# A constant row in layer 3's attention stage, added to x by GpSimd instead of by products of one row on TensorE

## The chip, the cores and the metric

The kernel runs on one NeuronCore of a Trainium2 chip. The metric is the device time of one execution in microseconds. The engines are TensorE (PE, the matrix products; PEld is its loading of the stationary operand), VectorE (DVE), ScalarE (ACT), GpSimd (POOL) and SyncE (SP), whose queue issues most of the DMAs. They run side by side and wait for one another by semaphores.

## The reference: what is computed

A transformer of four layers works on x, 2 x 1024 tokens of 256 floats. Each layer adds a gated attention stage and a gated mixture of experts to x. The change touches layer 3's attention stage only. There the "attention" is a linear map of the normalized x, and a row that is the same for every token of one batch element:

```
def _L3_xattn_ref(x1, x2, W, b):
    W1 = W[:, :d1]
    W2 = W[:, d1:]
    part1 = jnp.einsum('bld,ed->ble', x1, W1)
    part2 = jnp.einsum('bld,ed->be', x2, W2) / x2.shape[1]
    return part1 + part2[:, None, :] + b
...
x = x + jnp.tanh(g_xattn[3]) * _L3_xattn_ref(_layernorm(x, axis=-1), ctx_1024, L3_xattn_W, L3_xattn_b)
x = x + jnp.tanh(g_ffn[3]) * _L3_ffn_ref(_layernorm(x, axis=-1), ...)
```

`part2 + b` is the constant row (`rowB` in the kernel, one for each of two batch elements), and `tanh(g_xattn[3])` is the gate (`tgx`).

## The kernel before

x stays in SBUF as `X`, 16 tiles of 128 tokens x 256. The attention stages of layers 0, 2 and 3 work on pairs of tiles: `NP` = 8 pairs, four for each batch element. Everything is float32. Each engine has its own program, and the order of the work in it is written out by hand. One float32 product of the code is two MATMUL records in the trace, so a count of x4 there is two products.

In layer 3 each step `s` of the stage does this. VectorE makes the mean and variance of a pair (`stats_a`), GpSimd makes 1/sqrt of the variance (`rstd_a`), and VectorE writes the normalized pair (`norm_a`, semaphore `xn_ready`). TensorE turns the pair by four products with the identity (`turn_x`), and ScalarE copies the result to SBUF (`xT_ready`, line 1143). `part` on TensorE then multiplies it by the weights into one PSUM bank (line 927), and adds the constant row with a product that has one contraction row, ones times `rowB` (line 929). It signals `o_done`. VectorE adds the gated result to X (line 1498, `x_done`), makes the new statistics (`sg_ready`), GpSimd makes the root (`rstd_g`), and VectorE writes the pair normalized for the experts (`norm_g`, semaphore `xr_ready`). One step later TensorE turns that pair (`turn_r`), ScalarE copies it (line 1007, `xg_ready`), and TensorE makes the router's logits (`router`, line 566).

From step 4 on, TensorE also puts the shared expert's products for one tile into each step (`upward`, line 586, and `downward`, line 600), with ScalarE's activation between them (`hidden`, line 1039). After the last pair, the routing and the experts follow.

TensorE's order in a step is: `turn_x(s)`, `upward(s-4)`, `part(s)`, `turn_r(s-1)`, `downward(s-4)`, `router(s-1)`. VectorE's is: `norm_g(s-1)`, `norm_a(s+1)`, `stats_a(s+2)`, one tile of the shared expert, then the addition to X and the statistics of pair s.

SyncE issues, at the layer's start, the loads of x, of nine blocks of weights of 1024 KB, and of a bias table of 1024 KB. After these, on the same queue, it stores each pair that `norm_g` wrote to `xn_rows` in memory. `norm_g` has two buffers, so it waits for a store of two pairs ago:

```
if p > 1:
    v.wait_ge(tg_done, C0[l] + p - 1)
    v.wait_ge(xn_stored[p % 2], 16 * (CU[l] + p // 2))
```

`rowB` is made once, before the first pair, from products of TensorE (line 912) by two operations of VectorE (line 1478). Layer 2 has a similar addition of a constant row on GpSimd already (line 500), to x after half of the attention's result was added.

Of the kernel before, what the change touches and what calls it, by code (L numbers as in the profile page):

```python
# [13 lines left out]
P = 128  # L14
D = 256
DK = D // P
# [30 lines left out]
NP = NT // 2  # L47
NPB = NP // B
# [9 lines left out]
def bass_flamingo_moe_kernel(nc, a, out, xn_tokens, xn_rows, y_rows):  # L58
    with ExitStack() as ctx:
# [9 lines left out]
        X = sb("X", [P, NT, D])  # L69
# [7 lines left out]
        ones = sb("ones", [P, P])  # L77
# [56 lines left out]
        xta = [pair_turned(f0 + 2048), None, None, pair_turned(f3 + 2048)]  # L134
# [34 lines left out]
        W3x = W[:, t3 + 4096:t3 + 5120].rearrange("p (w k n) -> p w k n", w=2, k=DK)  # L169
        rowB = W[:, t3 + 5120:t3 + 5632].rearrange("p (b n) -> p b n", b=B)  # L170
# [25 lines left out]
        ps = [ctx.enter_context(nc.psum_tensor(f"ps{k}", [P, 512], F32)) for k in range(8)]  # L196
# [5 lines left out]
        xn_ready, t_done, xT_ready = sem("xn_ready"), sem("t_done"), sem("xT_ready")  # L202
        xr_ready, tg_done, xg_ready = sem("xr_ready"), sem("tg_done"), sem("xg_ready")
        x_done, x_half, qv_done = sem("x_done"), sem("x_half"), sem("qv_done")
# [23 lines left out]
        mx1, route, simset, gate_in, vready = sem("mx1"), sem("route"), sem("simset"), sem("gate_in"), sem("vready")  # L228
# [7 lines left out]
        class Steps:  # L236
# [4 lines left out]
            def then(self, ins):  # L241
                self.mark(ins)
                self.eng.wait_ge(self.s, self.count)
# [10 lines left out]
        C0 = [0, NP, NP + NT, 2 * NP + NT]  # L254
# [111 lines left out]
        def _(pool):  # L366
# [49 lines left out]
            for l in range(LAYERS):  # L416
                if l == 0 or l == 3:
                    lag = 1 if l == 0 else 0
                    rstd_a(l, 0, 0, 2)
                    rstd_a(l, 1, 2, 2)  # L420
                    for s in range(NP + lag):
                        if s + 2 < NP:
                            rstd_a(l, s + 2, 2 * (s + 2), 2)
                        if s >= lag:
                            rstd_g(l, s - lag, 2 * (s - lag), 2)
# [117 lines left out]
        def _(pe):  # L543
# [26 lines left out]
            for l in range(LAYERS):  # L570
# [34 lines left out]
                if l == 0:  # L605
                    for b in range(B):
                        for s in range(2):
                            for k in range(DK):
                                m = pe.matmul(ps[0][0:KH, (2 * b + s) * M:(2 * b + s + 1) * M],
                                              ctxT[:, k, b, s * KH:(s + 1) * KH], projT[:, k, :],  # L610
                                              start=(k == 0), stop=(k == DK - 1))
                    m.then_inc(set_pe, 1)
                    pe.wait_ge(set_act, 1)
                    for b in range(B):
                        for s in range(2):
                            m = pe.matmul(ps[1 + b][0:M, 0:D + 1], rfk[:, s, b, :], ctxr[:, s, b, :],
                                          start=(s == 0), stop=(s == 1))
# [38 lines left out]
                if l == 1:  # L656
                    pe.wait_ge(xw_in, 16 * 6)
                    for c in range(DK):
                        for k in range(DK):
                            m = pe.matmul(ps[c][:, 0:B * S2], qkvo[:, 1, k, c * P:(c + 1) * P],  # L660
                                          ctxT[:, k, :, :].rearrange("p b s -> p (b s)"),
                                          start=(k == 0), stop=(k == DK - 1))
# [245 lines left out]
                if l == 3:  # L908
                    pe.wait_ge(simset, 3)
                    for b in range(B):  # L910
                        for k in range(DK):
                            m = pe.matmul(ps[6][:, b * D:(b + 1) * D], csum[:, k, b:b + 1].to_broadcast([P, P]),
                                          W3x[:, 1, k, :], start=(k == 0), stop=(k == DK - 1))
                    m.then_inc(set_pe, 1)
                    pe.wait_ge(simset, 4)

                    def turn_x(p):
                        pe.wait_ge(xn_ready, C0[3] + p + 1)
                        wait(pe, xT_ready, C0[3] + p)
                        turn_pair(ps[5], xna[3][:, p % 2, :, :]).then_inc(t_done, 1)  # L920

                    def part(p):
                        pe.wait_ge(xT_ready, C0[3] + p + 1)
                        wait(pe, x_done, 3 * NT + 2 * (p - 1) if p > 1 else 0)
                        for t in range(2):
                            for k in range(DK):
                                pe.matmul(ps[2 + p % 2][:, t * D:(t + 1) * D], xta[3][:, p % 2, k, t, :], W3x[:, 0, k, :],  # L927
                                          start=(k == 0), stop=False)
                            m = pe.matmul(ps[2 + p % 2][:, t * D:(t + 1) * D], ones[0:1, :], rowB[0:1, p // NPB, :], start=False,
                                          stop=True)  # L930
                        m.then_inc(o_done, 1)
                    for s in range(NP + 1):
                        if s < NP:
                            turn_x(s)
                        if s >= 4:
                            upward(s - 4)
                        if s < NP:
                            part(s)
                        if s >= 1:
                            turn_r(3, s - 1)  # L940
                        if s >= 4:
                            downward(s - 4)
                        if s >= 1:
                            router(3, s - 1)
# [222 lines left out]
        def _(v):  # L1167
            for l in range(LAYERS):
                stp = Steps(v, v_step[l])
                then = stp.then  # L1170
# [297 lines left out]
                if l == 3:  # L1468
                    v.wait_ge(d_done, E0[3])
                    for k in range(DK):  # L1470
                        for b in range(B):
                            stp.mark(v.tensor_reduce(csum[:, k, b:b + 1], ctxT[:, k, b, :], AX.X, ALU.add))
                    stp.join()
                    v.wait_ge(xw_in, 16 * 11)
                    v.engine_nop().then_inc(simset, 1)
                    v.wait_ge(set_pe, 6)
                    for b in range(B):
                        stp.mark(v.scalar_tensor_tensor(rowB[:, b, :], ps[6][:, b * D:(b + 1) * D], 1.0 / S2, b3row,
                                                        ALU.mult, ALU.add))
                    stp.join()  # L1480
                    v.engine_nop().then_inc(simset, 1)
                    stats_a(0)
                    stats_a(1)
                    norm_a(0)
                    for s in range(NP + 1):
                        if s >= 1:
                            norm_g(s - 1)
                        if s + 1 < NP:
                            norm_a(s + 1)
                        if s + 2 < NP:  # L1490
                            stats_a(s + 2)
                        if s >= 5:
                            shared_rows(s - 5)
                        if s < NP:
                            v.wait_ge(o_done, NP + NT + s + 1)
                            for t in range(2):
                                i = 2 * s + t
                                v.scalar_tensor_tensor(X[:, i, :], ps[2 + s % 2][:, t * D:(t + 1) * D], tgx, X[:, i, :],
                                                       ALU.mult, ALU.add).then_inc(x_done, 1)
                            v.wait_ge(x_done, 3 * NT + 2 * (s + 1))  # L1500
                            stats_pair(s, MVG, sg_ready)
# [286 lines left out]
```

## Time and profile before

| | |
|---|---|
| median of 3 runs | 1923.09 us (1922.8 to 1932.41) |
| the profiled execution | 1930.92 us, span 1928.9 us |
| mean granted TensorE clock | 0.932 of full speed |
| PE busy | 1755.0 us, 91% of the span |
| PEld busy | 1574.4 us, 82% |
| DVE busy | 848.5 us, 44% |
| POOL busy | 644.0 us, 33% |
| ACT busy | 478.2 us, 25% |
| chain that ended last | PE 86%, DVE 6%, issue 3%, DMA 2%, ACT 2% |

The span runs from the first to the last instruction of the profiled execution, and all positions in the trace are counted from its start. The chain that ended last follows the work back from the last instruction to whatever released each piece. An engine's busy share tells nothing of its own about whether it sets the end. Layer 3's attention stage lies from about 1610 to 1700 us in the span.

### The profile page before, as it was taken

The numbers are of one execution on the slowest core, as the hardware profiler recorded it, in microseconds if no ns is written. First come the engines' busy times: TensorE is split into PE (matmuls) and PEld (weight loads), VectorE is DVE, ScalarE is ACT, GpSimd is POOL, SyncE is SP. The second block draws the span as 40 slices with busy tenths as digits, with TensorE's granted clock in tenths as the row PEclk, the third lists the DMA queues.
The fourth block names the chain that finished last, engine by engine and source line by source line (L and its number), as shares of the span: only waits on it lengthen the run. The fifth ranks groups of instructions, "written<-read, shape, count | busy, mean of one in ns | idle before, by whom it ended". The sixth has DMA issues, their size and how long they took to land.

```text
span 1928.9 us, 31818 instructions
## 1 busy us (share of the span) xinstructions
PE 1755.0 (91%) x11324; PEld 1574.4 (82%) x11324; DVE 848.5 (44%) x1847; ACT 478.2 (25%) x1536; POOL 644.0 (33%) x644
## 2 busy tenths in 40 slices
PE   6999999998899996899996889898999997998994
PEld 4898999998677775799984778897999995788994
DVE  4352222223678875455543343432333333464453
ACT  2421111111555551001101121322233230232331
POOL 2000333333576662244542211001333332103663
PEclk9999999999889996799996898998999996799997
DMA  7050222223600101222228000321222227112446
GB/s 299 23 205 30 62 34 39 38 34 62 255 29 26 31 27 49 55 46 49 50 42 314 1 17 17 159 73 48 34 39 39 34 37 275 46 44 55 70 72 161
DMA packets 73944, 145.63 MB, mean 75 GB/s; under 512 B 9517, under 2 KB 62049, under 8 KB 68929
## 3 DMA queue, kind: packets, MB, share of 16 engines
q0 software_dynamic: 32144, 45.93, 13.8%
q1 hardware_dynamic: 41649, 97.67, 13.4%
q8 instruction: 97, 1.59, 0.3%
q14 instruction: 54, 0.44, 0.1%
HBM read 101.76 MB, written 41.81 MB: 74 GB/s over the span
## 4 chain that ended last, share of the span: by engine, by line
PE 86%; DVE 6%; issue 3%; DMA 2%; ACT 2%; SPq 1%; POOL 0%; POOLq 0%; DVEq 0%; ACTq 0%
PE ps L586 33%; PE ps L600 28%; PE ps L720 3%; PE ps L691 3%; PE ps L967 2%; PE ps L958 2%; PE ps L706 2%; PE ps L551 1%; PE ps L927 1%; PE ps L566 1%; PE ps L756 1%; DVE W L1321 1%; PE ps L870 1%; DVE xn L1290 1%; PE ps L681 1%
## 5 line engine op out<-in xcount | busy, mean ns | idle before, releaser
L600 PE MATMUL ps<-W,misc 128*128 (+1 forms) x2200 | 508.1, 383 | 13.1 <-ACT misc L1039 11.6
L600 PEld LDWEIGHTS ps<-W,misc 128*128 128x128 f32 x2200 | 409.3, 192 | 65.5 <-ACT misc L1039 13.5
L521 POOL DMA_INDIRECT y_rows<-tiles,idx x127 | 210.1, 1655 | 473.7 <-DVE tiles L1659 462.3
L586 PEld LDWEIGHTS ps<-xT,arena 128*128 128x128 f32 x2496 | 293.3, 193 | 16.3 <-issue 12.4
L586 PE MATMUL ps<-xT,arena 128*128 128x128 f32 x2496 | 293.9, 276 | 11.7 <-issue 11.7
L1039 ACT ACTIVATE misc<-ps,b1T 128x128 f32<-128x128 f32 x660 | 182.5, 378 | 467.7 <-PE ps L586 467.6
L507 POOL DMA_INDIRECT tiles<-xn_rows,idx x137 | 137.3, 1002 | 319.0 <-DVEq L1628 200.2
L586 PEld LDWEIGHTS ps<-xT,W 128*128 128x128 f32 x1872 | 224.0, 194 | 7.7 <-issue 3.8
L586 PE MATMUL ps<-xT,W 128*128 128x128 f32 x1872 | 224.7, 277 | 3.1 <-issue 3.1
L1638 DVE COPY arena<-W 128x2048 f32 x78 | 102.9, 1320 | 233.2 <-PE ps L586 224.8
L586 PE MATMUL ps<-arena,W 128*128 128x128 f32 x1280 | 154.5, 279 | 1.4 <-issue 1.4
L586 PEld LDWEIGHTS ps<-arena,W 128*128 128x128 f32 x1280 | 151.0, 195 | 5.0 <-issue 3.9
L1025 ACT ACTIVATE misc<-ps 128x512 f32<-128x512 f32 x110 | 59.7, 595 | 336.1 <-PE ps L586 336.1
L1083 ACT ACTIVATE W<-W,negm 128x154 f32<-128x154 f32 x256 | 104.5, 413 | 5.1 <-DVE negm L1314 5.1
L1633 DVE COPY xT<-ps 128x256 f32<-128x256 f32 x156 | 65.3, 419 | 91.8 <-PE ps L967 91.8
L446 POOL TENSOR_TENSOR W<-W,misc 128x1024 f32<-128x1024 f32 x32 | 70.0, 2187 | 84.5 <-ACT W L1083 83.5
L1638 DVE COPY W<-W 128x2048 f32 (+1 forms) x78 | 76.5, 980 | 25.5 <-issue 25.3
L1659 DVE TENSOR_SCALAR tiles<-ps,gate 128x256 f32<-128x256 f32 x78 | 37.8, 484 | 108.8 <-PE ps L600 105.7
L691 PE MATMUL ps<-W,arena 128*128 128x462 f32 (+1 forms) x192 | 76.3, 536 | 0.3 <-ACT arena L1075 0.3
L600 PE MATMUL ps<-W,X 128*128 x312 | 73.7, 380 | 0.0
L720 PEld LDWEIGHTS ps<-tiles,W 128*128 128x128 f32 x512 | 63.6, 199 | 10.3 <-DVE W L1321 9.8
L720 PE MATMUL ps<-tiles,W 128*128 128x16 f32 x512 | 64.9, 264 | 5.9 <-DVE W L1321 5.9
(274 smaller groups left out, 1991.9 us busy)
## 6 DMA issues: line engine op xcount, KB each, us to landing
W<-in_w SPq DMA_DIRECT2D x18, 2048.0 KB, 18.0
W<-in_w SPq DMA_DIRECT2D x8, 1536.0 KB, 17.8
W<-in_w SPq DMA_DIRECT2D x9, 1024.0 KB, 17.3
y_rows<-X SPq DMA_DIRECT2D x64, 128.0 KB, 1.7
X<-y_rows SPq DMA_DIRECT2D x16, 512.0 KB, 6.4
xn_rows<-W SPq DMA_DIRECT2D x24, 256.0 KB, 2.1
tiles<-xn_rows,idx POOLq DMA_INDIRECT x137, 2.8
y_rows<-zb POOLq DMA_DIRECT2D x1, 2176.0 KB, 11.5
```

The lines of the kernel that those rows point to most:

```text
L446: m = pool.tensor_tensor(dst, PR[:, u, c * HC:(c + 1) * HC, k0:k1], side[:, u, k0:k1].unsqueeze(1).to_broadcast([P, HC, k1 - k0]), ALU.mult)
L507: pool.indirect_dma_start(xsl[u], None, xn_rows[0:ROWS_ALL, :], bass.IndirectOffsetOnAxis(ap=idx[:, j:j + 1].bitcast(U32), axis=0)).then_i ...
L521: pool.indirect_dma_start(y_rows[0:ROWS_ALL, :], bass.IndirectOffsetOnAxis(ap=idx[:, j:j + 1].bitcast(U32), axis=0), ysl[u], None, compute ...
L586: m = pe.matmul(ps[2 * u + c // 4][:, c % 4 * P:(c % 4 + 1) * P], W[:, E * WSIZE[l] + at:E * WSIZE[l] + at + P] if i < ns else w1[l][(i - ...
L600: m = pe.matmul(ps[4 + 2 * bank_set(l, i)][:, 0:D], hT[l][:, i % 2, c * P:(c + 1) * P], W[:, bass.ds(e * WSIZE[l] + (DK * up + c * D), D)] ...
L691: pe.matmul(ps[2 + g][:, 0:n * S2], qT[:, i % 2, c, :], KBD[:, c, i // NTB, 3 * g:3 * g + n, :].rearrange("p h s -> p (h s)"), start=True, ...
L720: m = pe.matmul(ps[7][:, at:at + w], PT[:, g, j * P:(j + 1) * P], Vh[:, b, 0, at:at + w], start=False, stop=False)
L1025: m = act.activation(hT[0][:, h, k * 512:(k + 1) * 512], ps[2 * u + k][:, :], ACT.Silu)
L1039: m = act.activation(hT[l][:, h, c * P:(c + 1) * P], ps[2 * u + c // 4][:, c % 4 * P:(c % 4 + 1) * P], ACT.Relu if l == 2 else ACT.Gelu, b ...
L1083: m = act.activation(PR[:, u, hh, :], PR[:, u, hh, :], ACT.Exp, bias=negm[:, u, hh:hh + 1], accum_out=rs[:, u, hh:hh + 1])
L1633: v.tensor_copy(xT[:, j % 2, :, :].rearrange("p k n -> p (k n)"), ps[5][:, 0:D]).then_inc(exT_ready, 1)
L1638: v.tensor_copy(w1[l][j % 2][:, 0:DK * up], W[:, bass.ds(e * WSIZE[l], DK * up)]).then_inc(w1_ready, 1)
```

## The change

Three edits, all for layer 3.

TensorE's `part` no longer has the product of one row: per pair four products stay and two go.

VectorE multiplies `rowB` by the gate once, before it signals that `rowB` is there (`simset`).

GpSimd adds the gated row to both tiles of a pair in X, 128 x 512 numbers in place, once VectorE has written the pair's normalization (`xn_ready`), since the normalization must read X without the row. It signals `qv_done`, and VectorE waits for that as well before it adds TensorE's result to the same pair.

```
@@ gpsimd, loop over the pairs
                     for s in range(NP + lag):
+                        if l == 3:
+
+                            if s == 0:
+                                pool.wait_ge(simset, 4)
+                            pool.wait_ge(xn_ready, C0[3] + s + 1)
+                            pool.tensor_tensor(X[:, 2 * s:2 * s + 2, :], X[:, 2 * s:2 * s + 2, :],
+                                               rowB[:, s // NPB, :].unsqueeze(1).to_broadcast([P, 2, D]), ALU.add).then_inc(qv_done, 1)
                         if s + 2 < NP:
                             rstd_a(l, s + 2, 2 * (s + 2), 2)
                         if s >= lag:
@@ tensor, part(p)
                         for t in range(2):
                             for k in range(DK):
-                                pe.matmul(ps[2 + p % 2][:, t * D:(t + 1) * D], xta[3][:, p % 2, k, t, :], W3x[:, 0, k, :],
-                                          start=(k == 0), stop=False)
-                            m = pe.matmul(ps[2 + p % 2][:, t * D:(t + 1) * D], ones[0:1, :], rowB[0:1, p // NPB, :], start=False,
-                                          stop=True)
+                                m = pe.matmul(ps[2 + p % 2][:, t * D:(t + 1) * D], xta[3][:, p % 2, k, t, :], W3x[:, 0, k, :],
+                                              start=(k == 0), stop=(k == DK - 1))
                         m.then_inc(o_done, 1)
@@ vector, once
                     stp.join()
+                    then(v.tensor_scalar(rowB, rowB, tgx, None, ALU.mult))
                     v.engine_nop().then_inc(simset, 1)
@@ vector, loop over the pairs
                             v.wait_ge(o_done, NP + NT + s + 1)
+                            v.wait_ge(qv_done, NP + s + 1)
```

TensorE, the first two pairs of layer 3, before. L551 is `turn_pair`, L927 and L929 are `part`; a row is an instruction of the code, x2 two alike.

```order
L551 MATMUL ps<-ident,W 128x128 [waits xT_ready,xn_ready,simset]
L551 MATMUL ps<-ident,W 128x128 x3
L927 MATMUL ps<-W 128x256 [waits xT_ready]
L927 MATMUL ps<-W 128x256
L929 MATMUL ps<-W,ones 128x256
L927 MATMUL ps<-W 128x256 x2
L929 MATMUL ps<-W,ones 128x256
L551 MATMUL ps<-ident,W 128x128 [waits xT_ready,xn_ready]
L551 MATMUL ps<-ident,W 128x128 x3
```

The same place of the changed kernel, whose lines stand 7 further down (L558 is `turn_pair`, L934 is `part`).

```order
L558 MATMUL ps<-ident,W 128x128 [waits xT_ready,xn_ready,simset]
L558 MATMUL ps<-ident,W 128x128 x3
L934 MATMUL ps<-W 128x256 [waits xT_ready]
L934 MATMUL ps<-W 128x256 x3
L558 MATMUL ps<-ident,W 128x128 [waits xT_ready,xn_ready]
L558 MATMUL ps<-ident,W 128x128 x3
```

The two products with `ones` of each pair are gone, and the four others stand in one row. Nothing else on TensorE changed its place.

GpSimd, from the start of layer 3's loop, before. L403 and L404 are `rstd_a`, L413 and L414 are `rstd_g`.

```order
L403 TENSOR_SCALAR VT<-MV 128x2 [waits sa_ready]
L404 TENSOR_TENSOR RSTD<-VT,mhalf 128x2 [waits pool_step]
L403 TENSOR_SCALAR VT<-MV 128x2 [waits sa_ready]
L404 TENSOR_TENSOR RSTD<-VT,mhalf 128x2 [waits pool_step]
L403 TENSOR_SCALAR VT<-MV 128x2 [waits sa_ready]
L404 TENSOR_TENSOR RSTD<-VT,mhalf 128x2 [waits pool_step]
L413 TENSOR_SCALAR VT<-MVG 128x2 [waits sg_ready]
L414 TENSOR_TENSOR RSG<-VT,mhalf 128x2 [waits pool_step]
```

The same place of the changed kernel; L427 is the addition.

```order
L403 TENSOR_SCALAR VT<-MV 128x2 [waits sa_ready]
L404 TENSOR_TENSOR RSTD<-VT,mhalf 128x2 [waits pool_step]
L403 TENSOR_SCALAR VT<-MV 128x2 [waits sa_ready]
L404 TENSOR_TENSOR RSTD<-VT,mhalf 128x2 [waits pool_step]
L427 TENSOR_TENSOR X<-X,W 128x512 [waits xn_ready,simset]
L403 TENSOR_SCALAR VT<-MV 128x2 [waits sa_ready]
L404 TENSOR_TENSOR RSTD<-VT,mhalf 128x2 [waits pool_step]
L413 TENSOR_SCALAR VT<-MVG 128x2 [waits sg_ready]
L414 TENSOR_TENSOR RSG<-VT,mhalf 128x2 [waits pool_step]
L427 TENSOR_TENSOR X<-X,W 128x512 [waits xn_ready]
```

Each pair's addition stands ahead of that step's `rstd_a` and `rstd_g`; the addition of pair 1 comes behind `rstd_g` of pair 0.

## Rows read from the trace of the kernel before

**Rows 1.** The page: busy shares, and TensorE's clock in 40 slices of 48.2 us.

```profile
PE 1755.0 (91%) x11324; PEld 1574.4 (82%) x11324; DVE 848.5 (44%) x1847; ACT 478.2 (25%) x1536; POOL 644.0 (33%) x644
...
PEclk9999999999889996799996898998999996799997
```

**Rows 2.** The chain that ended last, 1600 to 1720 us: start, us, what.

```profile
1635.97 2.07 PE ps L927 x4
1638.04 1.15 PE ps L929 x2
1639.19 2.01 PE ps L927 x4
1641.20 1.15 PE ps L929 x2
1642.35 1.06 PE ps L551 x4
...
1645.95 0.96 PE ps L551 x4
...
1647.59 2.07 PE ps L927 x4
...
1653.96 1.06 PE ps L551 x4
...
1658.51 3.41 PE ps L586 x16
...
1671.19 0.87 PE ps L927 x4
1672.06 0.62 PE ps L929 x2
1672.68 1.06 PE ps L927 x4
1673.75 0.62 PE ps L929 x2
1674.37 0.59 PE ps L551 x4
1674.96 1.73 PE ps L600 x8
```

**Rows 3.** PE by stretches: length, busy (instructions), granted clock, DMA share, GB/s.

```profile
1606.00:1616.00 10.00, 4.77 (x12) 0.50 0.79 239
1616.00:1636.00 20.00, 17.69 (x45) 0.50 1.00 419
1636.00:1656.00 20.00, 17.94 (x46) 0.50 0.37 144
1664.00:1692.00 28.00, 28.00 (x168) 1.00 0.09 29
```

**Rows 4.** Timeline of PE, 1604 to 1611 us: the products of `rowB`.

```profile
1605.90 3.78 PE L912 MATMUL ps<-W,small 128*128 128x256 f32 x8 [4.51 <-DVEq L1475]
```

**Rows 5.** The store of pair 0 (L317, 1626 to 1627 us): issue, and time to landing.

```profile
L317 SPq DMA_DIRECT2D xn_rows<-W x1: 377/377/377, 1626.5 to 1626.5; - x1
...
DMA to landing us min/median/max: 16.7/16.7/16.7
```

**Rows 6.** Timeline of DVE and POOL around the first and the third pair.

```profile
1611.42 0.75 DVE L1180 BATCH_NORM_STATS2 st<-X 128x6 f32<-128x256 f32 x2 [0.94 <-DMA X<-y_rows]
...
1645.46 0.74 DVE L1193 TENSOR_SCALAR W<-X,MVG,RSG 128x256 f32<-128x256 f32 x2 [1.13 <-POOL RSG L414]
...
1644.72 0.71 POOL L414 TENSOR_TENSOR RSG<-VT,mhalf 128x2 f32<-128x2 f32 x1
```

**Rows 7.** GpSimd's addition of layer 2, and its root beside VectorE there.

```profile
L500 POOL TENSOR_TENSOR X<-X,W x8: 1262/1265/1363, 1055.5 to 1176.8; 128x512 f32<-128x512 f32 x8
...
1068.73 1.02 POOL L404 TENSOR_TENSOR RSTD<-VT,mhalf 128x2 f32<-128x2 f32 x1
...
1068.50 0.69 DVE L1453 TENSOR_TENSOR W<-W 128x512 f32<-128x512 f32 x1
```

## The prediction

> **What bounds the kernel now.** I read the page first, then the chain that ended last around layer 3's attention stage, then the same stretch by windows for the clock, and last the timelines of VectorE and GpSimd and the landing times of the DMAs there. The page says that PE is busy in 91% of the span, and its clock line dips in a few slices, one of them around 1640 us [rows 1]. In the chain the reader is to see that the stage is TensorE's from end to end: the pieces of a step follow one another without a gap, and only ScalarE's copies of 0.6 us, of which two fall into a cold step, stand between them. Neither VectorE nor GpSimd has a piece there [rows 2]. So what TensorE saves is saved to the end, as long as nothing else becomes late.
>
> The second thing to see is the clock. From 1606 to 1656 us the granted clock is 0.50, which is the level of 1.2 GHz, though from 1616 on PE is busy for 17.7 and 17.9 of 20 us. By 1664 us it is 1.00, which is 2.4 GHz, and stays so [rows 3]. The rise falls into the 16 products of the first `upward` (L586) at 1658.5 and the products right behind them [rows 2]. So pairs 0 to 3 are multiplied at the low level and pairs 4 to 7 nearly all at the high one, and a product has two prices.
>
> **What is removed.** A low-level pair goes from 1635.97 to 1642.35: 2.07 + 1.15 + 2.01 + 1.15 = 6.38 us. Afterwards it is eight MATMUL records of the same shape in a row. The trace of before has just that, at the same clock, in the products of `rowB`: 3.78 us [rows 3, 4]. That leaves 2.60. The transposes behind a product of one row take 1.06, those behind products of 128 rows 0.96 or 0.95 [rows 2], so 0.1 comes on top: 2.7 us for a pair, 10.8 for four.
>
> At the high level a pair takes 0.87 + 0.62 + 1.06 + 0.62 = 3.17, and eight records of 128x256 (L600) take 1.73; the transposes go from 0.59 to 0.49 [rows 2]. 3.17 - 1.73 + 0.10 = 1.54, 6.2 for four pairs. The removal is thus worth 10.8 + 6.2 = 17.0 us if nothing else gets in the way. At the low level that is more than the 2.3 us of the removed records' own pieces, since the pieces around them are longer too where one row and 128 rows follow one another.
>
> **What is added.** The multiplication of `rowB` by the gate is one operation of VectorE on 128x512 numbers in SBUF. Two normalizations of 128x256 are 0.74 together [rows 6], so I take 0.75 with 0 and 0.94 as the ends. VectorE is idle for 0.94 us there, until the DMA of x lands [rows 6]. Cost nothing; without that cover 0.75 us, once.
>
> GpSimd's addition has the shape of layer 2's, 1.26 to 1.36 us [rows 7]. I take 1.3 us for each of eight. Pair s's addition follows `rstd_g(s-1)`. For pair 2 of before that root ended at 1644.72 + 0.71 = 1645.4, 3.1 us behind the end of the pair's products at 1642.35 [rows 2, 6]. So an addition is done 4.4 us after the pair ahead has ended. The products of two consecutive pairs end at least 5.4 us apart after the change (pair 0 to pair 1: 1.8 us of transposes and copy, 3.6 of products), later 8.9 at the low level and 7.0 at the high one. Cost nothing, with 1 us of cover in the tightest place. Queued behind the addition is `rstd_a(s+2)`, whose pair is wanted by TensorE two steps on, and then `rstd_g(s)`, which can't start before `part(s)` has ended anyway. Behind pair 7's root there is no addition, so the tail of the stage is as before.
>
> The two engines may also slow one another. In layer 2 a root beside a VectorE operation with two SBUF inputs took 1.02 instead of 0.71 [rows 6, 7]. Eight additions could hold `norm_g` back by up to 1.3 us each, which TensorE doesn't wait for: `turn_r(s)` comes a whole step later. The Trainium skill (SBUF — State Buffer, section "SBUF: two separate sides") calls the port pair of the two engines an exclusive lock, held for the whole instruction. By that rule the eight additions would block VectorE for their full time, which changes the sum by nothing while the work is covered, and by 10 us if it were on the path.
>
> **What becomes late next.** With shorter products TensorE meets something that the time of before hides. The store of pair 0 was issued at 1626.5 us and landed only 16.7 us later, at 1643.2 [rows 5], since it stands behind 10 MB of weights and bias on SyncE's queue, which keep the DMA engines at a share of 1.00 [rows 3]. `norm_g` of pair 2 waits for this landing. Before, it ran at 1645.46, 2.3 us behind it [rows 6]. After the change `part(2)` ends 3 x 2.7 = 8.1 us earlier, at 1634.2, and `norm_g(2)` would be due at 1637.4. The loads don't move, so it starts at about 1643.3, writes its pair in 0.65, and `turn_r(2)` can start at 1644.0. By TensorE's own work it would have started at 1653.96 - 10.8 = 1643.2. So 0.8 to 0.9 us of the gain is given back: TensorE waits, with `router(2)` and `turn_x(4)` queued behind. `norm_g(3)` waits for pair 1's store, which lands right behind, before it is due.
>
> **Sum.** 17.0 - 0.9 = 16.1 us. The profiled execution took 1930.92, so 1914.8. The median of the runs is 7.8 us below that execution, which I put down to the execution and not to this stage; 1923.1 - 16.1 = 1907.0.
>
> **The rivals.** First, the clock comes up earlier, and the stores don't hold. From 1616 to 1658 us a third of the large products had one row; without them TensorE runs eight records of 128 rows back to back, more like what stood ahead of the rise. The removed instructions kept PE just as busy in the trace, which speaks against it, but the row of 0.50 at 18 of 20 us busy shows that busy time alone does not bring the clock up. A low-level step is 11.6 - 2.7 = 8.9 us, of which 1.3 are copies, so at the high level 7.6 / 2 + 1.3 = 5.1. Two such steps and the first `upward` (3.41 to about 1.8) are 9.2 us: 1923.1 - 17.0 - 9.2 = 1897. But every us that TensorE gains ahead of `turn_r(2)` is lost to the landing at 1643.2, unless the loads end earlier, for which there is no reason. Chance 0.13. The Trainium skill (TensorE: Matmul & The Clock Gate, "What's actually happening") says that the default state is throttled and activity releases the throttle; by it a stage 90% busy should have been fast already, and the rows say otherwise.
>
> With the stores holding, an early clock can only shorten what lies between 1644.0 and the end of `upward(0)`: 8.0 us, of which 1.3 are copies, so 3.4 us, 1904 in all. I count that with the forecast. If the stores land before `turn_r(2)` wants them, it is 1906, too near to tell by time.
>
> Second, GpSimd's addition gets onto the path, by taking over 2.3 us beside VectorE's work. Each us above that costs up to 8; at 2.3 + 1 the result is 1915. Layer 2's eight additions never took more than 1.36 us. Chance 0.05.
>
> Third, TensorE's stage isn't what sets the end, and a DMA further on takes up the gain: 1923. The weights have landed by 1643 and the chain goes on with products, so little speaks for it. Chance 0.07.
>
> Fourth, slower: the clock doesn't rise in `upward(0)`, because TensorE waits ahead of `turn_r(2)` and starts anew. The work of 28.0 us at the high level [rows 3], less 3 x 1.54, is 23.4 us; at the low level it takes nearly twice that, plus 22: 1923.1 - 16.1 + 22 = 1929, and more if it lasts beyond the stage. It turns into a loss once 16 us of high-level work are done at the low one. Against it: before, the clock rose in the same 16 products after 50 us at the low level. Chance 0.05.
>
> **How the numbers follow.** Forecast 1907 with chance 0.70; its own range is 1903 to 1910. The range from 1899 to 1914 takes in part of the first rival and most of the second. A measurement of this kernel tells differences over 0.5%, 9.6 us, so faster means below 1913.5. Faster: 0.70 + 0.13 and some of the second, 0.85. Within 0.5%: the rest of the second, the third and half of the fourth, 0.11. Slower 0.04.
>
> **What would show it.** `part` of a low-level pair 3.8 us with no record on one row, and 1.7 at the high level; `turn_r(2)` released by `norm_g(2)` at about 1644 us, and that by the DMA `xn_rows`; VectorE's addition to X released by TensorE in all eight pairs, and GpSimd's additions at 1.3 us; the clock up by about 1653 us. I am wrong if the clock is up before 1640 and `turn_r(2)` doesn't wait, if GpSimd releases VectorE's addition, or if stretches behind the stage grow.

## The result, and the profile after

| | before | after |
|---|---|---|
| median of 4 runs on one chip | 1927.75 us (1922.8 to 1946.11) | 1906.12 us (1901.33 to 1908.7) |
| ratio after / before, 95% | | 0.9887 (0.9848 to 0.9925) |
| span of the profiled execution | 1928.9 us | 1905.5 us |
| layer 3's attention stage (first `turn_x` to last `router`) | 86.0 us | 70.2 us |

The changed kernel is faster by 1.1% in this comparison; forecast were 16.1 us, 0.84%, which lies inside the interval. Ratios here and below leave out runs over 1.5% above the fastest of their kernel: two of the ten of e2 and one of the four of e8. Of the 23.4 us between the two spans, 15.8 are the stage's own length, 0.7 lie behind it, and 6.9 lie ahead of it, where the two programs are the same but for one short operation of VectorE. Those 6.9 are no gain of the change: in the twelve profiles of this study that share all earlier layers the stage begins anywhere from 1603 to 1630 us, while what lies behind it is always 227.0 to 230.6 us long. So the stage's own length, from its first transpose to its last router product, is the measure used below. "us into the stage" counts from that first transpose. The length repeats: 70.2, 70.6 and 69.8 us in three profiles of the changed kernel.

The page of after. PE lost 32 instructions, not the 16 of one per product, since each product of one row had two records; POOL has 8 more and DVE one more [rows 1].

```profile
PE 1727.2 (91%) x11292; PEld 1561.7 (82%) x11292; DVE 853.8 (45%) x1848; ACT 478.3 (25%) x1536; POOL 655.9 (34%) x652
...
PEclk9999999999899996699996798998999998899997
```

The timeline of PE in the stage of after (start us, busy us, engine, line, operation, tiles, count, and in brackets the idle time ahead and who ended it). L934 is `part`, L558 the transposes, L573 `router`, L593 `upward`.

```profile
1607.53 1.09 PE L558 MATMUL ps<-ident,W 128*128 128x128 f32 x4 [5.27 <-issue]
1609.30 3.78 PE L934 MATMUL ps<-W 128*128 128x256 f32 x8 [0.69 <-ACT W L1148]
...
1614.62 3.78 PE L934 MATMUL ps<-W 128*128 128x256 f32 x8 [0.69 <-ACT W L1148]
...
1622.02 3.62 PE L934 MATMUL ps<-W 128*128 128x256 f32 x8 [0.69 <-ACT W L1148]
...
1629.06 3.65 PE L934 MATMUL ps<-W 128*128 128x256 f32 x8 [0.69 <-ACT W L1148]
1637.58 1.12 PE L558 MATMUL ps<-ident,W 128*128 128x128 f32 x4 [4.87 <-DVE W L1198]
...
1642.00 3.62 PE L593 MATMUL ps<-arena,W 128*128 128x128 f32 x16
1645.41 2.24 PE L934 MATMUL ps<-W 128*128 128x256 f32 x8
...
1653.08 1.89 PE L934 MATMUL ps<-W 128*128 128x256 f32 x8
```

The reader is to see three things. A `part` at the low level of the clock (1.2 GHz) takes 3.78 us, the price taken from [rows 4]. The transposes of `turn_r(2)` wait 4.87 us for VectorE, where a wait of 0.9 us was forecast. And `router(0)` at 1619.79 and `router(1)` at 1626.82 take 1.06 us for eight records, while the one at 1639.39 takes 1.88: the clock was already up for short stretches. The windows of PE say it outright (stretch, length, busy and instructions, granted clock, DMA share, GB/s):

```profile
1609.00:1618.00 9.00, 8.01 (x20) 0.50 0.99 410
1619.00:1622.00 3.00, 1.65 (x13) 1.00 1.00 421
1622.00:1626.00 4.00, 3.98 (x12) 0.57 1.02 426
1626.00:1629.00 3.00, 1.69 (x14) 1.00 1.02 423
1630.00:1632.00 2.00, 2.00 (x6) 0.50 1.00 418
1646.20:1670.00 23.80, 23.71 (x159) 1.00 0.10 34
```

Before, the clock stood at 0.50 (1.2 GHz) for the stage's first 48.8 us without a break [rows 3]. After, it goes up to 2.4 GHz 11.3 us into the stage, down at 14.7, up at 18.1, down at 21.5, up at 24.9, down at 28.3, and up for the rest of the stage at 38.6. The last fall comes while TensorE stands idle: `part(3)` ends 25.2 us into the stage, and `turn_r(2)` starts 30.1 us into it. Two more windows of PE, the first in this idle time and the second from the fall to the last rise:

```profile
1632.70:1635.70 3.00, 0.01 (x1) 1.00 0.89 336
1635.90:1646.10 10.20, 7.83 (x34) 0.50 0.17 58
```

VectorE's timeline of after shows who was late. L1198 is the normalization, L1505 the addition to X.

```profile
1622.42 1.67 DVE L1198 TENSOR_SCALAR W<-X,MVG,RSG 128x256 f32<-128x256 f32 x2 [1.13 <-POOL RSG L414]
...
1636.79 0.73 DVE L1198 TENSOR_SCALAR W<-X,MVG,RSG 128x256 f32<-128x256 f32 x2 [9.17 <-DMA xn_rows<-W]
```

Ahead of `norm_g(2)` VectorE stands idle for 9.17 us, where 1.13 are usual, until the store of pair 0 has landed. That store, by the DMA issues of SyncE:

```profile
L317 SPq DMA_DIRECT2D xn_rows<-W x1: 377/377/377, 1617.9 to 1617.9; - x1
...
DMA to landing us min/median/max: 18.8/18.8/18.8
```

And the chain that ended last (start, us, what) runs through the store, where before it ran through TensorE and ScalarE's copies [rows 2]:

```profile
1617.89 18.77 DMA xn_rows<-W
...
1637.12 0.42 DVE W L1198
...
1637.58 1.13 PE ps L558 x4
```

Counted from the stage's start, the store was issued after 10.4 us, before after 12.0, since pair 0 was ready earlier, and landed after 29.1 us, against 28.8 before [rows 5]. The earlier issue brought no earlier landing. In both it landed 0.7 us behind the last of the loads issued ahead of it.

### The profile page after: what moved, and what is told of

Its sections match the earlier page's. It is cut to its first block, busy times and chain, and to the rows that moved or that the text cites. A ratio compares the mean times of both kernels' runs of the same rounds, so it can differ in the third digit from the quotient of the medians.

```text
span 1905.5 us, 31772 instructions
## 1 busy us (share of the span) xinstructions
PE 1727.2 (91%) x11292; PEld 1561.7 (82%) x11292; DVE 853.8 (45%) x1848; ACT 478.3 (25%) x1536; POOL 655.9 (34%) x652
## 4 chain that ended last, share of the span: by engine, by line
PE 84%; DVE 6%; issue 3%; DMA 3%; ACT 2%; SPq 1%; POOL 1%; POOLq 0%; DVEq 0%; ACTq 0%
PE ps L593 33%; PE ps L607 28%; PE ps L727 3%; PE ps L698 3%; PE ps L972 2%; PE ps L963 2%; PE ps L713 2%; PE ps L558 1%; PE ps L573 1%; DMA xn_rows<-W 1%; PE ps L763 1%; DVE W L1326 1%; DVE xn L1295 1%; PE ps L877 1%; ACT misc L1044 1%
## 5 line engine op out<-in xcount | busy, mean ns | idle before, releaser
L607 PE MATMUL ps<-W,misc 128*128 (+1 forms) x2200 | 505.1, 381 | 13.2 <-ACT misc L1044 11.6
L607 PEld LDWEIGHTS ps<-W,misc 128*128 128x128 f32 x2200 | 406.9, 191 | 64.8 <-ACT misc L1044 13.8
L593 PEld LDWEIGHTS ps<-xT,arena 128*128 128x128 f32 x2496 | 293.1, 193 | 16.4 <-issue 12.5
L593 PE MATMUL ps<-xT,arena 128*128 128x128 f32 x2496 | 293.7, 276 | 11.7 <-issue 11.7
L593 PEld LDWEIGHTS ps<-xT,W 128*128 128x128 f32 x1872 | 224.4, 194 | 8.1 <-issue 4.3
L593 PE MATMUL ps<-xT,W 128*128 128x128 f32 x1872 | 225.3, 278 | 3.2 <-issue 3.1
L593 PE MATMUL ps<-arena,W 128*128 128x128 f32 x1280 | 154.5, 279 | 1.4 <-issue 1.4
L593 PEld LDWEIGHTS ps<-arena,W 128*128 128x128 f32 x1280 | 151.0, 195 | 5.0 <-issue 3.9
## 6 DMA issues: line engine op xcount, KB each, us to landing
W<-in_w SPq DMA_DIRECT2D x9, 1024.0 KB, 17.2
```

The source lines that it names most:

```text
L593: m = pe.matmul(ps[2 * u + c // 4][:, c % 4 * P:(c % 4 + 1) * P], W[:, E * WSIZE[l] + at:E * WSIZE[l] + at + P] if i < ns else w1[l][(i - ...
L607: m = pe.matmul(ps[4 + 2 * bank_set(l, i)][:, 0:D], hT[l][:, i % 2, c * P:(c + 1) * P], W[:, bass.ds(e * WSIZE[l] + (DK * up + c * D), D)] ...
```

## The experiments

Each was timed against the kernel before, whose medians in the four sets were 1928.07 (25 runs), 1927.77 (7), 1933.01 (13) and 1930.65 (17). Its own runs spread over some 25 us, and its profiles and those of its variants differ as much in where the stage begins; so stage lengths decide below, and the times confirm.

**The changed kernel again, twice.**

> The changed kernel again, timed beside the other kernels of this call. By my sum the stage from the first transposes of layer 3 to the end of the last router product is 16 us shorter than before (about 70 instead of 86 us), and the run with it about 1907. In its profile VectorE should wait some 9 us for the DMA xn_rows ahead of the third pair's normalization for the experts, and TensorE about 5 us behind it. The rival that GpSimd's addition is on the path expects GpSimd to release VectorE's addition to X somewhere.

> The changed kernel once more, in five rounds against the one before, since whole runs of either spread over some 25 us and the two ratios so far are 0.989 and 0.994. The stage's 15.5 to 15.8 us of the profiles are 0.8% of the whole, so 0.992, with a stage of 70.2 to 70.6 us in this profile too. A ratio outside 0.988 to 0.996 would say that the change moves something outside the stage.

Measured: stage 70.6 and 69.8 us; 1913.98 us, ratio 0.9942 (0.9903 to 0.9982, 10 runs), and 1916.97 us, ratio 0.9937 (0.9900 to 0.9973, 12 runs). The second profile had a span of 1927.3 us, and its stage was as short as ever but began at 1630 us. All three intervals of the changed kernel hold 0.992, which is what 15.8 of 1929 us make; 1.1% in the first comparison was on the lucky side. So was its median of 1906.12 us so near the forecast 1907: these two sets have 1914 and 1917 us, but beside 1928 and 1931 for the kernel before, which the forecast put at 1923. What holds is the difference, about 14 us.

**The stores taken off the path.** In layer 3 each pair's normalization gets a buffer of its own in memory that is free there, so that nothing waits for a store.

```
+    xra3 = W[:, f3 + 9216:f3 + 9216 + 4096].rearrange("p (u t n) -> p u t n", u=NP, t=2)
+    xr_buf = lambda l, p: xra3[:, p, :, :] if l == 3 else xra[l][:, p % 2, :, :]
...
-                if p > 1:
+                if p > 1 and l < 3:
                     v.wait_ge(tg_done, C0[l] + p - 1)
                     v.wait_ge(xn_stored[p % 2], 16 * (CU[l] + p // 2))
```

On the changed kernel:

> The changed kernel with eight store buffers for layer 3 in place of two, so that no normalization waits for a store. My theory, that the landing of the first store takes up what the shorter and partly faster products gain: the stage is about 25 us shorter than before (61 instead of 86), 8 to 9 us shorter than in the changed kernel, about 1897. The rival, that the landing costs only the 0.9 us of my sum since TensorE would not have got there much earlier: 1 us shorter than in the changed kernel. A second rival, that VectorE and GpSimd set the pace once the wait is gone: 2 to 4 us shorter.

On the kernel before:

> The kernel before, with the products of one row, and with the eight store buffers. My theory: no change, the stage stays at 86 us within 0.5, since the store lands 2 us before its waiter is due, and the clock stays at the low level up to the first upward. The rival, that the buffers help by themselves: several us shorter.

Measured: e1 stage 61.6 us, 1905.19 us, ratio 0.9896 (0.984 to 0.9952, 4 runs); e2 stage 86.0 us, 1931.82 us, ratio 0.999 (0.9949 to 1.0031, 10 runs). PE's timeline of e1, where `turn_r(2)` (L560, the second row) no longer waits:

```profile
1628.88 3.59 PE L936 MATMUL ps<-W 128*128 128x256 f32 x8 [0.69 <-ACT W L1150]
1632.31 0.60 PE L560 MATMUL ps<-ident,W 128*128 128x128 f32 x4
1633.60 1.06 PE L575 MATMUL ps<-gateT,arena 128*128 128x8 f32 x8 [0.69 <-ACT arena L1014]
```

The clock's first five changes are where they were after the change (11.0, 14.5, 17.9, 21.3, 24.7 us into the stage), and then it stays up. So of rival 1, whose price without the stores was 26 us, e1 shows 24.4, and the stores keep 8.6 more back in the changed kernel. Free buffers alone are worth nothing: in the kernel before the store lands 2.2 us ahead of its waiter, and with the products of one row the clock stays down, which PE's window of e2 shows:

```profile
1616.00:1656.00 40.00, 35.76 (x90) 0.50 0.69 281
```

**The same number of products, but of 128 rows.** GpSimd isn't used here. The row is added by TensorE as before, only that the stationary operand is all 128 rows of `ones`, and `rowB`, which holds the same row on every partition, is scaled by 1/128 once. Buffers as in e2.

```
-  m = pe.matmul(ps[...], ones[0:1, :], rowB[0:1, p // NPB, :], start=False, stop=True)
+  m = pe.matmul(ps[...], ones[:, :], rowB[:, p // NPB, :], start=False, stop=True)
...
+  then(v.tensor_scalar(rowB, rowB, 1.0 / P, None, ALU.mult))
```

> The kernel before with the eight store buffers, and the row added by a product of 128 rows (ones times the row divided by 128, on all partitions) in place of one with a single row; the number of products is that of before. The theory that the products of a single row are what kept the clock down and cost extra at their edges: the clock comes up in the first pairs at times, and the stage is about 20 to 23 us shorter than before, though not one product was removed. The rival, that the clock depends on how long TensorE is busy and products cost the same whatever their rows: no clock rise before upward, and at most 4 us shorter from the edges.

Measured: stage 64.8 us, 1904.49 us, ratio 0.9879 (0.9843 to 0.9916, 10 runs). PE's windows of e5, then one `part` in its timeline (L929, and L931 with `ones`):

```profile
1607.00:1614.00 7.00, 6.25 (x16) 0.50 0.98 358
1615.00:1621.00 6.00, 4.63 (x29) 1.00 1.01 425
1625.00:1660.00 35.00, 32.94 (x220) 1.00 0.38 149
```

```profile
1615.69 1.13 PE L929 MATMUL ps<-W 128*128 128x256 f32 x4 [0.69 <-ACT W L1145]
1616.66 0.59 PE L931 MATMUL ps<-W,ones 128*128 128x256 f32 x2
1617.09 1.03 PE L929 MATMUL ps<-W 128*128 128x256 f32 x4
1617.95 0.59 PE L931 MATMUL ps<-W,ones 128*128 128x256 f32 x2
```

With e2 this is the sharpest pair of the study: same order and buffers on every engine, and but for the one scaling of `rowB` ahead of the stage only the rows of 16 products differ, 1 against 128. The stage is 21.2 us shorter, and the clock comes up after 7.6 us instead of 48.7. What held it down was that these products have one row: as many with 128 rows let it rise. The wait or the addition on GpSimd have no part in it. e5's stage is 3.2 us longer than e1's 61.6, but that is not the whole price of its 16 products: at the high level a `part` of e5 takes 2.59 us to the next row's start and one of e1 1.73, which makes 6.9 us for eight, and e5's clock is at the low level for 11.0 us of its stage where e1's is for 17.9.

**What GpSimd's addition costs.** In e3 it is left out of the changed kernel, with VectorE's wait for it; in e4 the products of one row are put back beside it; e6 is e3 with the buffers of e1.

```
-  pool.tensor_tensor(X[:, 2 * s:2 * s + 2, :], X[:, 2 * s:2 * s + 2, :],
-                     rowB[:, s // NPB, :].unsqueeze(1).to_broadcast([P, 2, D]), ALU.add).then_inc(qv_done, 1)
...
-  v.wait_ge(qv_done, NP + s + 1)
```

> Leaves the constant row out of layer 3 altogether: the changed kernel without GpSimd's additions and VectorE's waits for them, so only the removal of the products is left. My theory, that the additions cost nothing: the stage as in the changed kernel, 70.2 to 70.6 us, with the wait for the store still in it. The rival that VectorE and GpSimd hold each other up on the path: up to 8 us shorter than the changed kernel. In either case VectorE's normalizations for the experts, 1.67 us for a pair beside an addition, should be back at 0.73.

> Adds the row twice: the changed kernel with the products of one row put back, so only what is added is left. My theory: the stage is 86.0 us as before, the additions and the longer normalizations beside them are covered by TensorE's products, and the clock rises in the first upward. The rival: up to 1 us longer for each pair, 94 us.

> Leaves the constant row out of layer 3 altogether, with eight store buffers: TensorE's products as in the version with buffers, without GpSimd's additions. It shows what the additions cost once no store hides them. My theory, that they are covered: 60 to 62 us against 61.6. The rival, that VectorE's lost 0.9 us for each pair is on the path by now: 55 us or less.

Measured, one run each: e3 stage 70.7 us, 1912.11 us; e4 stage 86.1 us, 1919.88 us; e6 stage 59.1 us, 1904.12 us. Beside 69.8 to 70.6 and 86.0, the additions cost nothing that shows in the changed kernel and nothing in the kernel before. e6 is 2.4 us shorter than e1, but this isn't VectorE's longer normalizations on the path: in e1's stage TensorE waits for ScalarE alone, and the only wait for VectorE is one of e6. PE's waits in the stage of e1 (us in total, times, longest), and the one of e6:

```profile
PE ps L936 <- ACT W L1150: 2.7, 4, 0.7
PE ps L575 <- ACT arena L1014: 2.1, 3, 0.7
PE ps L609 <- ACT misc L1046: 1.2, 2, 0.8
```

```profile
PE ps L553 <- DVE W L1193: 0.8, 1, 0.8
```

The clock differs. e6's goes up 4.7 us into the stage, down at 11.6, and up again at 18.4, so it is low for 11.6 us against e1's 17.9. Half of the 6.3 us less the 0.8 us of waiting is an estimate of 2.4 us, the whole difference. That early rise isn't due to the missing additions, since e7 below has them and rises at 4.7 us too. Where the first pairs run at the high level the additions can be felt: `turn_r(0)` waits 1.31 us for VectorE in the third profile of the changed kernel and 1.72 in e7, but 0.79 in e3 and e6, which have no additions. PE's row of e3 shows the same wait as after, with no addition in the kernel; then e4's window of PE, with the additions and the clock still down:

```profile
1642.37 1.12 PE L551 MATMUL ps<-ident,W 128*128 128x128 f32 x4 [4.96 <-DVE W L1191]
```

```profile
1605.00:1646.00 41.00, 36.87 (x96) 0.50 0.67 273
```

**One product of one row for each pair instead of two.** It writes both tiles' 512 columns and stands ahead of the four others. Buffers as in e2.

```
+  pe.matmul(ps[2 + p % 2][:, :], ones[0:1, :],
+            rowB[0:1, p // NPB, :].unsqueeze(1).to_broadcast([1, 2, D]), start=True, stop=False)
   for t in range(2):
       for k in range(DK):
-          pe.matmul(..., start=(k == 0), stop=False)
-      m = pe.matmul(..., ones[0:1, :], rowB[0:1, p // NPB, :], start=False, stop=True)
+          m = pe.matmul(..., start=False, stop=(t == 1 and k == DK - 1))
```

> The kernel before with eight store buffers, and the row put into the bank by one product of one row for both tiles of a pair, ahead of the four products of 128 rows: the same columns of one-row work, but half as many changes between one and 128 rows, and the products of 128 rows stand together. If the clock needs stretches of 128-row products, it comes up early in some pairs, and the stage is 70 to 77 us instead of 86.0, of which about 3 are the saved edges. If one-row work anywhere in a step keeps the clock down: 83 us.

Measured: stage 68.8 us, 1909.91 us, ratio 0.9888 (0.9841 to 0.9935, 4 runs), a little better than expected. The same count of one-row columns as before, gathered in one place for each pair, gives back 17.2 of e5's 21.2 us, and the clock rises after 7.7 us. So one-row work in a step does not forbid the rise by itself. PE's windows and timeline of e9:

```profile
1616.00:1623.00 7.00, 6.25 (x14) 0.50 1.00 357
1624.00:1637.00 13.00, 10.25 (x54) 1.00 1.01 425
```

```profile
1617.84 2.07 PE L927 MATMUL ps<-W,ones 1*128 1x512 f32 x2 [0.69 <-ACT W L1145]
1619.84 3.78 PE L931 MATMUL ps<-W 128*128 128x256 f32 x8
```

The run changes both the count and the order, and does not tell which of them brings the clock up.

**The stores ahead of the loads.** On the changed kernel SyncE issues three blocks of weights (the shared expert's and the two of the loop below), the stores of pairs 0 and 1, and only then the other loads.

```
-                for e in range(early):
+                for e in range(2 if l == 3 else early):
                     weights(l, e)
...
+                        if l == 3 and p == 1:
+                            rest()
```

> The changed kernel with its two store buffers, but six of the nine blocks of weights and the bias table are issued on SyncE's queue behind the store of the second pair instead of ahead of the first. If the wait is the queue's (the store behind 10 MB of loads), the first store lands within some 6 us of its issue, TensorE doesn't wait, and the stage is 61 to 63 us as with eight buffers. If stores are slow for another reason (contention of the DMA engines whatever the order): the wait stays and the stage is 70 us.

Measured: stage 70.5 us, no shorter; 1921.03 us, ratio 0.993 (0.9892 to 0.9968, 10 runs). The expectation missed by 8 us or so, and the DMA issues of SyncE show where they went. The first store, then the third:

```profile
L319 SPq DMA_DIRECT2D xn_rows<-W x1: 377/377/377, 1624.6 to 1624.6; - x1
...
DMA to landing us min/median/max: 2.1/2.1/2.1
```

```profile
L319 SPq DMA_DIRECT2D xn_rows<-W x1: 377/377/377, 1637.9 to 1637.9; - x1
...
DMA to landing us min/median/max: 16.8/16.8/16.8
```

The first store lands in 2.1 us instead of 18.8, and the parts of pairs 2 to 5 start 14.8, 21.9, 29.8 and 37.4 us into the stage, nearly as in e1 with 14.4, 21.4, 29.3 and 36.9. The second store, with the loads issued right behind it, lands in 2.3 us. The third store stands behind the second batch of loads, and the wait comes back, in VectorE's timeline of e7:

```profile
1654.84 0.73 DVE L1202 TENSOR_SCALAR W<-X,MVG,RSG 128x256 f32<-128x256 f32 x2 [6.60 <-DMA xn_rows<-W]
```

So the 17 to 19 us come with the loads ahead of the store: the same transfer of the same size takes 2.1 us where none is still under way ahead of it. In the profiles the store, or in e7 the third, lands within 1.1 us of the last load ahead of it, which speaks for its place in the queue. But the first store of e7 also found the DMA engines idle, and no run put a store on another queue while the loads moved, so order and full DMA engines aren't told apart. Moving the loads moved the wait: the part of pair 6 starts at 52.7 instead of e1's 43.9 us, behind two waits of TensorE for VectorE (1.79 and 1.88 us) and with the clock low from 42.2 to 52.5 us, where e1's stays up. Only the buffers removed the wait.

**Two better versions.** Layer 2 has products of one row too (`simrow` against `ones`). e8 is e1, and e10 is e5, each with both operands widened to 128 rows, of which 127 rows of `simrow` hold zeros.

```
-  pe.matmul(..., ones[0:1, :], simrow[0:1, p // NPB, :], ...)
+  pe.matmul(..., ones[:, :], simrow[:, p // NPB, :], ...)
```

> A version meant to be faster: the changed kernel with eight store buffers, and in layer 2 the row of similarities added by a product of 128 rows (127 of them zero) in place of one with a single row. If single rows cost at their edges and hold down the clock there as well, layer 2's attention stage is 5 to 15 us shorter and the whole about 1890. If layer 2's pace is set by its chain of the other engines, no change there and the time of the version with buffers alone, 1897 to 1905.

> No work for GpSimd at all: the kernel before with eight store buffers and with products of 128 rows in place of those of one row, in layers 2 and 3. If full rows alone give the gain: layer 3's stage 64 to 66 us and layer 2's about 166 instead of 176 to 182, together some 30 us below the kernel before, 1895. If layer 2's shorter stage in the other version was chance: 1905.

Measured: e8 1890.12 us, ratio 0.9752 (0.9706 to 0.9799, 4 runs), e10 1893.87 us, ratio 0.9812 (0.9759 to 0.9865, 4 runs). Layer 3's stage is 61.2 and 64.7 us as in e1 and e5. Layer 2's, from the start of its first similarity product to that of its last product of the projection, is 166.3 and 168.8 us, against 175.7 to 183.0 in the twelve other profiles. The rows of these 32 records, in e8 and in the kernel before (ns: least, median, most; first and last start), and PE's windows around them in the same order:

```profile
L842 PE MATMUL ps<-simrow,ones x32: 294/294/466, 1036.6 to 1117.9; 128*128 128x154 f32 x32
```

```profile
L833 PE MATMUL ps<-simrow,ones x32: 289/393/622, 1033.5 to 1123.7; 1*128 1x154 f32 x32
```

```profile
1037.00:1118.00 81.00, 68.05 (x354) 0.86 0.28 117
```

```profile
1033.00:1124.00 91.00, 79.31 (x358) 0.80 0.25 107
```

The wider product is no dearer: the least is 294 ns against 289, and the medians, 294 against 393, also hold what the clock and the neighbours did. The granted clock of the stretch goes from 0.80 to 0.86. How much of the 10 us is the clock and how much the change between operands of one and of 128 rows was not separated.

## Why the prediction was right

**What bounds the stage.** Right in kind and wrong in size: TensorE sets the first 25 us, and then it waits 4.9 us for the store of pair 0 and `norm_g(2)` behind it, where 0.9 us were forecast.

**The prices of the removed products.** Right. A low-level part takes 3.78 us as forecast (3.58 from its start to the next row's) and a high-level one 1.73 from its start to the next row's. At the high level a whole step is 6.96 us long instead of 8.56, 1.60 gained where the sum had 1.54. Nor is the total of the two halves of the stage far off: `turn_r(2)` starts 30.05 us into the stage, 39.41 before, 9.4 gained where the sum had 10.8 less 0.9, so 9.9. From there to the stage's end 6.4 us were gained, forecast 6.2. Together 15.8, 15.5 and 16.2 us in three profiles, forecast 16.1.

**The path to `turn_r(2)`.** This step failed, and the total hid it. The prediction kept the clock at 1.2 GHz until about 1653 us and so had TensorE arrive 0.9 us ahead of the store. The clock rose three times before `turn_r(2)`. TensorE's own work up to there was 14.2 us shorter (39.4 before, 25.2 after), not 10.8, and it then waited 4.87 us, not 0.9. Two sizes were off, by 3.4 and 4.0 us, and cancelled, since whatever TensorE gains ahead of a fixed landing is lost at it. The prediction had said this in its first rival: the first half of that rival (an early clock) is true, given 0.13 without the stores and counted with the forecast if they hold. e1 shows its full price, 24.4 us measured against 26.

**The landing.** Nearly right in mechanism: the loads don't move, so the store's landing doesn't either (29.1 us into the stage, 28.8 before). e7 shows that without unfinished loads ahead of it a store lands in 2.1 us.

**GpSimd's additions.** Right. They took 1.256 to 1.277 us, forecast 1.3, and none released VectorE's addition to X. TensorE released it in four pairs, not in all eight: in the other four VectorE was itself busy until it. e3 and e4 show no cost beyond the 0.8 us by which the three profiles of the changed kernel differ among themselves. The normalization beside an addition took 1.67 us instead of 0.73, which is 0.94 more, beside seven of the eight additions, inside the bound of 1.3. The Trainium skill (SBUF — State Buffer, section "SBUF: two separate sides") describes the port pair that the two engines share as an exclusive lock. The trace agrees: beside the first addition, from 1607.65 to 1608.90 us, the first tile's normalization took 1.35 us instead of 0.41 and ended 0.15 us behind the addition. The scaling of `rowB` took 0.48 us, forecast 0.75 at most, with 0.90 us of VectorE's idle time behind it.

**The fourth rival.** It had the clock stay down after a wait of TensorE, and its first half happened. The clock was up when the wait began, fell 3.1 us into it, and rose again only 38.6 us into the stage, 8.5 us behind the wait; e1, without the wait, stayed up from 24.7. In the two other profiles of the changed kernel the clock fell inside the wait too. Of the 8.6 us between the changed kernel and e1, 4.9 are the wait, 0.3 lie ahead of it, and 3.4 lie behind it, at the low level. The 3.4 us that the prediction still allowed an early clock behind the landing were lost in this way, and so the total stayed at the forecast. The rival's 22 us didn't come, since the clock rose in `part(4)`, right behind the 16 products of `upward(0)`.

**The clock.** The sum assumed that its level depends on where the program is; it depends on what the products are. e2, e4 and the kernel before stay at 1.2 GHz for the stage's first 49 us, with PE busy for 35.76 of 40 us in e2; e5 does so for 7.6 us with 6.25 of 7 us busy, the same share. The Trainium skill (TensorE: Matmul & The Clock Gate, section "What's actually happening") has activity release the throttle. The rows agree with it only in part: PE's busy time does not tell before and e5 apart, the rows of their products do. Exactly what raises the clock stays open, since e9 rises too, with one-row products in every step.

## What to carry to other kernels

A product with one row of contraction is no cheaper than one with 128, among such products it is dearer (0.62 against 0.43 us for the two records at the high level), and it may hold TensorE's clock down around it (a stage of 86.0 against 64.8 us for the same number of products); make it full (repeat the row and scale by 1/128, or pad with zeros), gather it into one, or move it to an engine that is idle. Ahead of costing a saving on the busiest engine, list what else must arrive at a fixed time: gains ahead of such a point are lost at it, and here a buffer removed the wait where a new order of the queue only moved it. Count too what happens to the clock in the wait: here it fell in the idle time, and the work behind paid for it. When a total comes out right, check the steps, since two errors can cancel.

## What the runs showed of the hardware that was not expected

- Between products of one and of 128 rows, a start takes longer. At the low clock starts of records of 256 columns lie 0.43 us apart among 128 rows, 0.56 at the change, each way, and 0.59 at the next start behind it; at the high clock 0.22, 0.30 to 0.31 and 0.32. In e5, with 128 rows throughout, they lie 0.22 apart at the change too. This is why the rows around the removed ones shrank.
- TensorE's clock can go up and down between its two levels several times within 30 us of one loop, and up to the wait the changes come at the same distances from the stage's start in after and e1, within 0.4 us. The third profile of the changed kernel has its first rise at 7.0 us, not 11.3.
- TensorE's clock fell 3 us into a wait of 5 us in all three profiles of the changed kernel, and came back 8.2 to 8.5 us behind the wait.
- A store of one pair lands after 2.1 us or after 16.7 to 18.8 (before, after, e7), by whether unfinished loads stand ahead of it on its queue.
- Kernels that differ in one stage start it up to 27 us apart. A single pair of profiles would have given this change 23.4 us, of which 15.8 are its own.
